# A two-layer graph kernel: one-hot rows three groups ahead in place of two, fewer picked steps in the tail's first chunk, and one batch behind a scan

**Profiler page.** The page is one execution under the profiler, slowest core; times in us unless marked ns, Lnnn a source line. Parts: engine busy times, 40 slices in busy tenths (PEclk is TensorE's granted clock), DMA queues, the critical chain, the costliest instruction groups (busy, mean ns, idle before and its releaser), DMA issues.

```text
span 3584.0 us, 56507 instructions
## 1 busy us (share of the span) xinstructions
PE 3100.0 (86%) x15667; PEld 2698.8 (75%) x15667; DVE 2686.9 (75%) x4925; ACT 1020.1 (28%) x608; POOL 2642.4 (74%) x2805
## 2 busy tenths in 40 slices
PE   5899999999999999994069999999999999999900
PEld 4788888888888888883058888888888888888700
DVE  6888988888898888886457677676767677676733
ACT  2122222222222222220123333333333333433310
POOL 7777777777777777774767777777777777777666
PEclk7999999999999999997589999999999999999955
DMA  3221211212122221212122323232232323232221
GB/s 100 44 67 43 66 44 44 66 43 66 43 66 44 44 66 43 66 41 59 36 63 61 103 61 101 61 91 72 66 96 61 102 61 102 61 101 44 67 61 39
DMA packets 133159, 230.02 MB, mean 64 GB/s; under 512 B 68279, under 2 KB 114008, under 8 KB 123401
## 3 DMA queue, kind: packets, MB, share of 16 engines
q0 software_dynamic: 89216, 68.70, 12.6%
q1 hardware_dynamic: 40690, 158.93, 12.5%
q10 hardware_dynamic: 3094, 0.88, 0.2%
HBM read 139.17 MB, written 89.11 MB: 64 GB/s over the span
## 4 chain that ended last, share of the span: by engine, by line
PE 52%; DVE 25%; issue 10%; POOL 5%; ACT 4%; DMA 1%; DVEq 0%; ACTq 0%; POOLq 0%
PE ps_c L906 50%; DVE scan L1157 11%; POOL rows_sb L827 5%; DVE rows_sb L1208 4%; DVE rows_sb L1188 4%; ACT node_wide L629 3%; PE ps_hist L893 2%; DVE ps_t L1183 1%; DVE hot_both L1110 1%; DVE hot_both L1113 1%; DVE gath L1256 1%; POOL gath L753 1%; ACT ps_t L687 0%; ACT ps_hist L687 0%; DVE mask L1197 0%
## 5 line engine op out<-in xcount | busy, mean ns | idle before, releaser
L906 PE MATMUL ps_c<-table,node_wide 128*128 128x480 f32 (+1 forms) x13800 | 2984.7, 376 | 221.9 <-issue 145.7
L906 PEld LDWEIGHTS ps_c<-table,node_wide 128*128 128x128 f32 x13800 | 2566.4, 188 | 598.1 <-issue 151.3
L753 POOL DMA_INDIRECT gath<-x_rows,idx x1281 | 1208.9, 944 | 423.0 <-issue 389.7
L753 POOL DMA_INDIRECT gath<-c_rows,idx x1275 | 1207.2, 947 | 407.4 <-issue 387.9
L629 ACT ACTIVATE node_wide<-rows_sb 128x2560 fp32r<-128x2560 bf16 (+1 forms) x351 | 810.4, 2309 | 2180.0 <-DVE rows_sb L1188 2162.9
L1208 DVE TENSOR_TENSOR rows_sb<-ps_c,mask 128x960 f32<-128x960 f32 (+1 forms) x351 | 398.3, 1135 | 609.4 <-PE ps_c L906 593.6
L1157 DVE TENSOR_TENSOR_SCAN scan<-ps_t,scan,gath 128x64 f32<-128x64 f32 (+1 forms) x2496 | 610.5, 328 | 3.1 <-ACT gath L693 1.7
L1188 DVE TENSOR_TENSOR rows_sb<-ps_t,threshold 128x2560 bf16<-128x2560 int16 (+1 forms) x351 | 515.3, 1468 | 12.2
L1214 DVE TENSOR_REDUCE gath<-rows_sb 128x96 f32<-128x960 f32 (+1 forms) x351 | 398.8, 1136 | 12.1
L827 POOL DMA_INDIRECT rows_sb<-scan_rows,end_sb x196 | 185.0, 944 | 62.1 <-issue 59.1
L1110 DVE TENSOR_TENSOR hot_both<-ps_t,dst_lo 128x896 bf16<-128x896 f32 x208 | 224.3, 1078 | 7.9 <-PE ps_hist L893 7.9
(11 more groups left out here) (125 smaller groups left out, 412.0 us busy)
## 6 DMA issues: line engine op xcount, KB each, us to landing
scan_rows<-scan SPq DMA_DIRECT2D x50, 1536.0 KB
spread<-edge_attr SPq DMA_DIRECT2D x24, 1536.0 KB
gath<-c_rows SPq DMA_DIRECT2D x2112, 0.2 KB
gath<-x_rows SPq DMA_DIRECT2D x2112, 0.2 KB
gath<-x_rows,idx POOLq DMA_INDIRECT x1281, 2.5
gath<-c_rows,idx POOLq DMA_INDIRECT x1275, 2.4
srcs<-src_key SPq DMA_DIRECT2D x37, 448.0 KB, 4.2
gath<-c_rows ACTq DMA_DIRECT2D x704, 0.2 KB
```

What stands on the lines that cost most here:

```text
L753: pool.indirect_dma_start(gath[:, slot, t * D:(t + 1) * D], None, table, bass.IndirectOffsetOnAxis(ap=idx[:, slot, t:t + 1], axis=0),).the ...
L906: mm = pe.matmul(made if R_OF[j] < R else acc[ring][:, g, :], node_wide[:, ring, j, g, :], table[:, part, j * W_ROW:j * W_ROW + R_OF[j] * ...
```

**Starting point.**

- median of 3 runs: 3588.38 us (3587.21 to 3588.91)
- the profiled execution's own time: 3585.78 us
- its span: 3584.0 us
- mean granted TensorE clock: 0.944
- TensorE matmul busy: 3100.0 us (86%)
- VectorE busy: 2686.9 us (75%)
- GpSimd busy: 2642.4 us (74%)
- ScalarE busy: 1020.1 us (28%)

**Task.**

```python
def _L0_gnn_ref(h, theta_w, theta_b, phi_w, phi_b, src, dst):
    phi_all = h @ phi_w.T + phi_b
    diff = h[dst] - h[src]
    e = diff @ theta_w.T + theta_b + phi_all[src]
    out = jax.ops.segment_max(e, dst, num_segments=N_NODES)
    return jnp.where(jnp.isneginf(out), 0.0, out)

def _L1_gnn_ref(node_feat, edge_feat, src, dst, eps):
    m = jax.nn.relu(node_feat[src] + edge_feat)
    neigh = jax.ops.segment_sum(m, dst, num_segments=N_NODES)
    return (1.0 + eps[0]) * node_feat + neigh

x = _layernorm(x + _L0_gnn_ref(x, theta_w, theta_b, phi_w, phi_b, src, dst))
x = _layernorm(x + _L1_gnn_ref(x, edge_attr_48, src, dst, eps))
```

**Change tried.**

`HOT_AHEAD` is 3: after the evacuation of a group, VectorE writes the one-hot rows of the group three on, in place of two; three groups are written ahead of each layer's first. In the tail's first chunk TensorE picks 8 steps in the first layer and 10 in the second, in place of 14; the remaining 6 and 4 steps are gathered by GpSimd. The histogram's batches are spread otherwise over the steps of the odd slot and of the tail, with two in place of one after the tail's last group.

```diff
-    BATCHES_OF = [[(), (0,), (1, 2), (3, 4), (5,), (6, 7), ()], [(), (0, 1), (2, 3), (4, 5), (6, 7), (), ()]]
+    BATCHES_OF = [[(), (0,), (1, 2), (3, 4), (5,), (6, 7), ()], [(), (0,), (1, 2), (3, 4), (5, 6), (7,), ()]]
...
-    TAIL_BATCHES_OF = [[(), (0, 1), (2, 3), (4,), (5, 6), (7, 8), ()], [(), (9, 10), (11, 12), (13, 14)]]
-    LAST_BATCHES = (15,)
+    TAIL_BATCHES_OF = [[(), (0, 1), (2, 3), (4, 5, 6, 7)], [(), (8, 9), (10, 11), (12, 13)]]
+    LAST_BATCHES = (14, 15)
...
+    HOT_AHEAD = 3
...
-    TAIL_PICKED = [[PICKED, 8], [PICKED, 8]]
+    TAIL_PICKED = [[8, 8], [10, 8]]
...
-                if i + 2 < n:
-                    node_hot_group(number + 2, layer, pair, slot, i + 2)
+                if i + HOT_AHEAD < n:
+                    node_hot_group(number + HOT_AHEAD, layer, pair, slot, i + HOT_AHEAD)
                 elif tail_number(pair, slot) != 1:
-                    node_hot_group(number + 2, layer, pair + slot, 1 - slot, i + 2 - n)
+                    node_hot_group(number + HOT_AHEAD, layer, pair + slot, 1 - slot, i + HOT_AHEAD - n)
...
-                for i in range(2):
+                for i in range(HOT_AHEAD):
                     node_hot_group(layer * LAYER_GROUPS + i, layer, 0, 1 - layer, i)
```

**Estimate beforehand.** The prediction took GpSimd's gathers to set the pace of both loops, with waits only in the tails; about 19 us saved in the first layer and 16 us in the second, 35 us together, gave 3553.5 us, range 3547 to 3565 us.

**After the run.** Faster: a run takes 1.0% less time than it did.

| | before | after |
|---|---|---|
| median | 3587.8 us (3586.45 to 3588.91, 4 runs) | 3551.03 us (3550.06 to 3551.49, 4 runs) |
| ratio | | 0.9899, 95% interval 0.9884 to 0.9914 |
| span of the profiled execution | 3584.0 us | 3549.3 us |
| mean granted TensorE clock | 0.944 | 0.935 |
| TensorE matmul busy | 3100.0 us | 3055.5 us |

What follows compares the result with a forecast made beforehand.

Steps and rivals of the forecast that it cites:

- The sum: Both layers' tails: about 19 us gained in the first layer and 16 us in the second, 35 us together.
- what GpSimd waited in the tails: GpSimd's waits for the third tail chunk's indices, 19.0 us (first layer) and 21.0 us (second), forecast to go.
- its ten added gathers: Tails: GpSimd gets 6 and 4 gathers more, 7.5 and 5.0 us, taken off the gain from its ended waits.
- GpSimd sets the pace of both loops: Both layers' loops: GpSimd starts 962 gathers in 1200 us, one every 1.25 us, with no wait left.
- the earlier rows shorten the loops by nothing: Loops: removing TensorE's waits, some 42 us in the second layer, only brings TensorE and VectorE earlier to the tail.
- the lead: From loops into tails: TensorE and VectorE arrive earlier, helping the first tail chunk's scan end before GpSimd is through.
- three and two picked groups fewer: Tail's first chunk: its scan waits for three groups fewer (26 us) in the first layer, two (17 us) in the second.
- VectorE's lateness in the first layer: First layer's end: VectorE, late with batches and scans, was some 8 us behind GpSimd's last gather; this goes too.
- The way to the other side: Tails: early one-hot group stalls VectorE, GpSimd keeps its waits, added gathers cost 12.5 us: 3601 us; slower: chance 0.04.

**Why the prediction was right in its time and wrong in what carries it.**

The main cause: writing one-hot rows three groups ahead shortened the chain through TensorE, ScalarE and VectorE, which had set the end, until GpSimd's gathers, so far about 20 us ahead of it at each layer's tail, set it instead. With the earlier rows (and the loop's new batches) and the tail's picks left at 14, the kernel took 3541.4 us; with the whole change 3551.0; with the fewer picks alone 3554.4; before, 3587. The fewer picks were not needed for the gain, and beside the earlier rows they cost 9.6 us of it.

- **The time.** Forecast 3553.5 us in a range of 3547 to 3565, measured 3551.03. The sum was about 19 us in the first layer and 16 in the second; the traces show 19.9 and 15.0. It came out because it was taken from what GpSimd waited in the tails, 19.0 and 21.0 us, less its ten added gathers of 1.25 us, with some 8 us in the first layer by which VectorE was late, and that limit holds whatever ends the waits. So the agreement of the time says nothing for the prediction's account of the loops.
- **That GpSimd sets the pace of both loops before the change: wrong.** GpSimd had no wait to speak of in 1200 us (0.6 us for indices in the first layer's), and this was taken for the pace. But an engine can be full and still ahead: with 44 gathers left out of the kernel before, one of each loop chunk and 55 us of GpSimd's time, it took 3586.3 us against 3586.8, and GpSimd's waits for indices grew by 62.0 us. The chain of work that ended last in the kernel before said so already: TensorE 52% and VectorE 25%, GpSimd 5%. The Trainium skill, in "Perfetto Trace Analysis", section "What 'DMA-bound' means", counts an issuing engine whose sequencer track is solid with DMA among the ways to be DMA-bound. Read as a test, that calls the kernel bound by GpSimd before the change as well, which the runs don't bear out. The track was as solid before as after, 962 gathers in 1200 us, and only after the change did it bind: the same 44 gathers left out of the changed kernel gave back 43.5 us. The measurement decides: here the solid track bound only where others waited for it (VectorE waited 5.9 us for gathered rows in the second layer before, 107.0 us after).
- **That the earlier rows shorten the loops by nothing and only bring TensorE and VectorE to the tail sooner: half right.** The gathers' rate did not change, and the lead did arrive: the first layer's tail had its first scan at 1614.4 us before, and at 1590.6 with the earlier rows and 14 picks. But the loops' chain was the one that ended last, so that lead was the gain and not an addition to it. It was larger than what could be gained: with the 44 gathers left out of the changed kernel, TensorE did 5631 matmuls in 1200 us of the second layer's loop, where the kernel before did 5440.
- **That three and two picked groups fewer, 26 and 17 us, help to end the scan before GpSimd is through: true, but not needed.** They are a substitute for the lead. Alone they gain 32.5 us, the lead alone 45.4, both 36.8, because both remove the same waits of GpSimd; and once these are gone the ten gathers that replace the picks lie on the path: the two medians with the earlier rows differ by 9.6 us, the ten gathers are worth 12.5. In the changed kernel VectorE stood 10.85 us before the first tail scan, waiting for gathered rows.
- **That VectorE's lateness in the first layer, some 8 us behind GpSimd, goes too: right.** After the change the last short scan waits 4.86 us for its gather, where before it came after VectorE's own work. The earlier rows did this (with the loop's new batches): with the fewer picks alone the last scan still started 7.9 us after the last gather without waiting for it.
- **The way to the other side, a one-hot group that asks for its sources too soon.** The stall came, and GpSimd's waits did not stay. Timeline of the changed kernel in the two tails:

```profile
1546.83 0.29 DVE L1185 TENSOR_SCALAR ps_t<-srcs 128x128 int32<-128x128 int32 x1 [2.35 <-DMA srcs<-src_key]
...
3310.12 0.29 DVE L1185 TENSOR_SCALAR ps_t<-srcs 128x128 int32<-128x128 int32 x1 [5.36 <-DMA srcs<-src_key]
```

VectorE waited 2.35 and 5.36 us for the sources of the next chunk and was still early for the gathers.

What the loop's moved batches are worth by themselves was not tried, and the first layer's share of the lead may be partly theirs. The traces speak for the one-hot rows: in that layer's loop TensorE waited 16.4 us for widened rows before and not at all after, while its waits for the batches stayed at 12.4 and 13.4 us. The second layer has no batches, so its lead is the rows' alone.

**What to carry to other kernels.**

Of two engines that are both nearly full, the one that sets the end is the one that others wait for: look for the other one's slack where the stream ends (here GpSimd's 19 and 21 us before the last chunks), or take some of its work away and see whether the time moves. Two cures for the same wait do not add up; time each alone, since the one that costs the now binding engine something, here ten gathers, may have become a loss. After a chain has been shortened, ask which engine binds next and move work off that one.

**What the hardware showed beside this.**

TensorE's clock fell where the tail made it idle, and the next groups ran longer. Stretches of the changed kernel: a full one, then 9 us idle, the group after it, then 17 us nearly idle in the second layer and the two groups after it (PE, PEld, DVE, ACT, POOL, clock, DMA):

```profile
1576.00:1585.00 9.00, 9.00 (x48) 7.62 (x47) 0.00 (x0) 0.00 (x0) 6.87 (x8) 1.00 0.13 23
1585.00:1594.00 9.00, 0.00 (x0) 0.00 (x0) 7.20 (x26) 0.00 (x0) 6.87 (x8) 0.67 0.14 19
1594.00:1605.00 11.00, 10.63 (x40) 8.87 (x40) 10.90 (x30) 2.35 (x1) 8.26 (x10) 0.81 0.23 57
...
3331.00:3348.00 17.00, 0.62 (x4) 0.23 (x2) 8.50 (x14) 7.10 (x6) 12.76 (x14) 0.64 0.14 20
3348.00:3368.00 20.00, 19.23 (x80) 16.41 (x80) 15.97 (x52) 3.52 (x4) 15.10 (x16) 0.88 0.37 106
```

At a granted clock of 1.00, which is 2.4 GHz, a group of 40 matmuls took 8.74 us in the kernel before; the first after the idle stretch took 10.63 us at a mean of 0.81, between that level and the 1.2 GHz one. It is not on the path here, since GpSimd sets the end.
